# A recurrent attention and FP4 feed-forward kernel: the state update with plain keys stationary and W masked per batch

**Trace summary.** The page is one execution under the profiler, slowest core; times in us unless marked ns, Lnnn a source line. Parts: engine busy times, 40 slices in busy tenths (PEclk is TensorE's granted clock), DMA queues, the critical chain, the costliest instruction groups (busy, mean ns, idle before and its releaser), DMA issues.

```text
span 1543.2 us, 97724 instructions
## 1 busy us (share of the span) xinstructions
PE 1395.9 (90%) x44194; PEld 930.6 (60%) x44194; DVE 1232.8 (80%) x3229; ACT 764.8 (50%) x2387; POOL 942.7 (61%) x2060
## 2 busy tenths in 40 slices
PE   4689999999999999999999999999999999999886
PEld 2455666666666566666666666666666666666653
DVE  5778788888888888888888888878888888888863
ACT  4345455555555545544555554554555555545331
POOL 5665656666666666666666666656666666666420
PEclk9679999999999999999999999999999999999897
DMA  4232333333333332333333233333333333333310
GB/s 134 50 64 46 77 69 61 72 72 55 73 74 63 62 79 64 64 72 72 56 72 76 56 68 79 70 54 76 65 62 73 74 62 64 79 73 52 66 31 10
DMA packets 450817, 101.84 MB, mean 66 GB/s; under 512 B 407264, under 2 KB 433504, under 8 KB 450400
## 3 DMA queue, kind: packets, MB, share of 16 engines
q1 hardware_dynamic: 450400, 95.59, 31.2%
HBM read 53.59 MB, written 41.94 MB: 62 GB/s over the span
## 4 chain that ended last, share of the span: by engine, by line
PE 37%; POOL 34%; DVE 12%; issue 8%; ACT 6%; DMA 2%; SPq 1%; POOLq 0%; ACTq 0%; DVEq 0%
PE ps_f L1044 9%; PE ps_c L1051 6%; PE ps_qk L1011 5%; POOL newton L585 3%; POOL newton L584 3%; POOL newton L587 3%; PE ps_c L1193 3%; POOL prod L361 3%; POOL prod L367 2%; PE ps_qk L1031 2%; PE ps_tr L1025 2%; POOL pack L530 2%; PE ps_tr L1037 2%; POOL S_old L575 2%; POOL rn L588 2%
## 5 line engine op out<-in xcount | busy, mean ns | idle before, releaser
L1044 PE MATMUL ps_f<-wguT,xqT 128*128 128x512 f32 (+1 forms) x768 | 353.7, 584 | 15.3 <-ACT hqT L675 15.2
L1051 PE MATMUL ps_c<-wdT,hqT 128*128 128x256 f32 (+1 forms) x768 | 215.1, 408 | 1.2 <-ACT hqT L675 1.0
L1044 PEld LDWEIGHTS ps_f<-wguT,xqT 128*128 128x128 f32 x768 | 131.7, 191 | 107.0 <-issue 65.6
L367 POOL TENSOR_TENSOR prod<-ta,mid 128x64 f32<-128x64 f32 (+1 forms) x192 | 112.6, 604 | 114.8 <-DVE mid L1376 114.7
L584 POOL TENSOR_TENSOR newton<-ss,rn 128x32 f32<-128x32 f32 x192 | 90.0, 469 | 110.5 <-DVE rn L1614 100.5
L1051 PEld LDWEIGHTS ps_c<-wdT,hqT 128*128 128x128 f32 (+1 forms) x768 | 131.5, 190 | 39.4 <-issue 22.5
L1031 PEld LDWEIGHTS ps_qk<-KQ,S 32*32 32x32 f32 x8192 | 88.7, 108 | 110.2 <-issue 90.5
L1031 PE MATMUL ps_qk<-KQ,S 32*32 32x32 f32 x8192 | 107.4, 196 | 38.6 <-issue 36.6
L1193 PE MATMUL ps_c<-wprojT,oxT 128*128 128x512 f32 x256 | 134.2, 649 | 4.3 <-issue 2.8
L792 ACT ACTIVATE xn_a<-xa,ln_a 128x256 f32<-128x256 f32 x64 | 38.5, 601 | 199.7 <-POOL ln_a L522 199.7
L1025 PE MATMUL ps_tr<-W,ktm 32*32 32x32 f32 x8192 | 95.5, 196 | 29.8 <-issue 29.8
(11 more groups left out here) (172 smaller groups left out, 3361.0 us busy)
## 6 DMA issues: line engine op xcount, KB each, us to landing
gram_dram<-gram SPq DMA_DIRECT2D x64, 256.0 KB, 3.6
lane<-gram_dram SPq DMA_DIRECT2D x64, 256.0 KB
ta_dram<-ta SPq DMA_DIRECT2D x64, 256.0 KB, 3.3
tpa<-ta_dram SPq DMA_DIRECT2D x512, 32.0 KB, 2.3
xc<-in_x SPq DMA_DIRECT2D x64, 128.0 KB, 3.0
xa<-in_x SPq DMA_DIRECT2D x64, 128.0 KB, 3.3
out_dram<-outb SPq DMA_DIRECT2D x64, 128.0 KB
wprojT<-in_w_proj SPq DMA_DIRECT2D x1, 800.0 KB, 4.9
```

Of the source, the lines that this page charges most:

```text
L367: return eng.tensor_tensor(products(m, w), cells(o, o, (ROW, w), (1, w), (0, w)), y.unsqueeze(1).broadcast_to([P, w, w, w]), ALU.mult)
L1044: last = nc.tensor.matmul(FFN_BANKS[i][:, 0:hi - lo], xqT[:, c, :], wguT[:, c, lo:hi], start=(c == 0), stop=(c == KC - 1))
L1051: last = nc.tensor.matmul(ps_c1[:, 0:D], hqT[0:w, c, :], wdT[0:w, c, :], start=(c == 0), stop=(c == FC - 1))
```

**Old kernel.**

| | before |
|---|---|
| time, median of 3 | 1551.07 us |
| the profiled execution's own time | 1544.9 us |
| span of the profiled execution | 1543.2 us |
| TensorE (PE) busy | 1395.9 us (90%), 44194 matmul records |
| TensorE weight loads (PEld) | 930.6 us (60%) |
| VectorE (DVE) busy | 1232.8 us (80%) |
| ScalarE (ACT) busy | 764.8 us (50%) |
| GpSimd (POOL) busy | 942.7 us (61%) |
| granted TensorE clock, mean | 0.969 |
| chain that ended last | PE 37%, POOL 34%, DVE 12%, issue 8%, ACT 6% |

**Computes.**

```python
def step(S, inp):
    q_t, k_t, v_t, a_t, b_t = inp
    Sk = jnp.einsum('bhij,bhj->bhi', S, k_t)
    a = a_t[..., None, None]
    b = b_t[..., None, None]
    S = a * (S - b * Sk[..., :, None] * k_t[..., None, :]) + b * v_t[..., :, None] * k_t[..., None, :]
    o = jnp.einsum('bhij,bhj->bhi', S, q_t)
    return (S, o)
...
x = x + attention(_layernorm(x), Wqkv, Wg, bg, Wb, bb, Wout)      # q, k are L2-normalised per head
gate = fp4_linear(_layernorm(x), w_gate)
y = fp4_linear(_layernorm(x), w_up)
x = x + fp4_linear(_silu(gate) * y, w_down)
```

**Change tried.** The update keeps the plain decayed keys of a head pair stationary (32 by 32) and moves W, masked per batch, 64 columns for both batches: 32 matmuls per chunk in one piece, where there were 64 in two. ACT no longer masks the keys; it writes two masked copies of W straight from PSUM, beside the plain W that attend reads. The update's result moves from bank ps_tr to ps_c1, and with it the Gram matrix goes to ps_vg, the value and gate projection to ps_tr, the down projection to ps_vg, and the turned xn_a to ps_c0. The keys get a second buffer. The residual and decayed_gram move from VectorE to GpSimd, the 8-wide products whole_a and whole_c from GpSimd to VectorE. Every engine has a new order, with attend one turn later and one more turn in all.

```diff
-        kt = sb("kt", [P, D])
+        kt = sb("kt", [P, 2, D])
-        ktm = sb("ktm", [P, 2, D])
+        Wm = sb("Wm", [P, H8, 2, Q32])
...
-            def update(half):
-                for c, d, rows, cols in groups(half):
-                    pair = slice(c * Q32, (c + 1) * Q32)
-                    last = nc.tensor.matmul(ps_tr[rows, cols], ktm[rows, d, pair], W[rows, pair], start=True, stop=True)
+            def update(m):
+                for c in range(H8):
+                    for r in range(QUADS):
+                        last = nc.tensor.matmul(ps_c1[quad(r), c * 2 * Q32:(c + 1) * 2 * Q32], kt[quad(r), m & 1, c * Q32:(c + 1) * Q32],
+                                                Wm[quad(r), c].rearrange("p d e -> p (d e)"), start=True, stop=True)
...
+            def update_all(m):
+                pe.wait_ge(wm_ready, m + 1)
+                update(m).then_inc(updated, 1)
...
-            def masked_keys(m):
-                for d in range(2):
-                    last = nc.scalar.activation(ktm[:, d], kt[:], ACT.Identity, scale=pm[:, d:d + 1])
-                last.then_inc(ktm_ready, 1)
+            def mask_w(m):
+                act.wait_ge(w_done, m + 1)
+                for d in range(2):
+                    last = nc.scalar.activation(Wm[:, :, d], ps_qk[:, 0:D].rearrange("p (c e) -> p c e", c=H8), ACT.Identity,
+                                                scale=pm[:, d:d + 1])
+                last.then_inc(wm_ready, 1)
...
+            def residual(m):
+                nc.gpsimd.tensor_tensor(R[:], vb[:, m & 1], rg[:, KQ_K], ALU.add).then_inc(r_ready, 1)
+            def decayed_gram(m):
+                nc.gpsimd.tensor_tensor(by_step, lane[:, m & 1].rearrange("p s (k t) -> p s k t", k=2),
+                                 gam[:, 1:STEPS + 1].unsqueeze(2).broadcast_to([P, STEPS, 2, STEPS]), ALU.mult).then_inc(gram_decayed, 1)
+            def whole_a(m):
+                right_by_k(nc.vector, 0, 8).then_inc(whole_1, 1)
+            def whole_c(m):
+                left_by_k(nc.vector, 0, 8).then_inc(whole_3, 1)
...
             def turn(n):
-                at(n - 3, gate_up_2)
-                at(n + 1, gram_low)
-                at(n - 3, gate_up_0)
-                at(n - 1, solve_low)
-                at(n - 3, gate_up_1)
-                at(n - 1, spread_decays)
-                at(n - 1, solve_high)
-                at(n - 4, down_low)
-                at(n - 1, attend_low)
-                at(n - 4, down_high)
-                at(n - 1, attend_high)
-                at(n + 2, project_vg)
-                at(n - 1, turn_o)
-                at(n - 1, update_high)
-                at(n - 1, update_low)
-                at(n + 3, turn_xn_a)
-                at(n - 1, attention_out)
-                at(n, read_low)
-                at(n + 3, project_qk)
-                at(n, read_high)
-                at(n - 2, turn_xq)
-                at(n - 3, turn_hq)
-                at(n + 2, gram_high)
+                at(n - 2, attend_high)
+                at(n + 1, project_vg)
+                at(n - 2, attend_low)
+                at(n - 3, turn_xq)
+                at(n + 2, project_qk)
+                at(n - 1, read_high)
+                at(n - 2, turn_o)
+                at(n - 5, down_high)
+                at(n - 1, read_low)
+                at(n - 4, turn_hq)
+                at(n - 2, attention_out)
+                at(n + 1, gram_low)
+                at(n - 3, gate_up_1)
+                at(n - 1, spread_decays)
+                at(n + 1, gram_high)
+                at(n - 3, gate_up_0)
+                at(n - 1, solve_low)
+                at(n + 3, turn_xn_a)
+                at(n - 3, gate_up_2)
+                at(n - 1, solve_high)
+                at(n - 4, down_low)
+                at(n - 1, update_all)
...
-            for n in range(4, NT + 4):
+            for n in range(4, NT + 5):
```

More of the change, by code:

```diff
@@ L533, in masked, with newton_steps @@
                                                ALU.mult)
+            def newton_steps(m):
+                if at_an_end(m):
+                    pool.wait_ge(norms_ready, m + 1)
+                for i in range(NEWTON_STEPS):
+                    own.step(nc.gpsimd.tensor_tensor(newton[:], ss[:], rn[:], ALU.mult))
+                    own.step(nc.gpsimd.tensor_tensor(newton[:], newton[:], rn[:], ALU.mult))
+                    if i < NEWTON_STEPS - 1:
+                        own.step(nc.gpsimd.tensor_scalar(newton[:], newton[:], -0.5, 1.5, ALU.mult, ALU.add))
+                        own.step(nc.gpsimd.tensor_tensor(rn[:], newton[:], rn[:], ALU.mult))
+                nc.gpsimd.tensor_scalar(newton[:], newton[:], -0.5, 1.5, ALU.mult, ALU.add)
             def gates(m):
@@ L601, in head @@
                 rstd_of_a(2)
+                chunk_decays(0)
+                decayed_gram(0)
                 newton_steps(1)
                 gates(1)
+                eights_c(0)
+                key_ends(0)
                 pack_scales(1)
                 rstd_of_a(3)
[L606 to L611, removed]
+                residual(0)
                 newton_steps(2)
+                decayed_gram(1)
                 gates(2)
@@ L616, in head @@
                 chunk_decays(1)
-                whole_a(1)
-                whole_c(1)
+                rstd_of_a(4)
+                newton_steps(3)
                 key_ends(1)
                 state_decayed(0)
-                newton_steps(3)
+                decayed_gram(2)
+                gates(3)
+                chunk_decays(2)
+                pack_scales(3)
+                eights_c(2)
+                key_ends(2)
                 rstd_of_c(0)
-                gates(3)
-                pack_scales(3)
+                residual(1)
                 rstd_of_a(5)
[L626 to L629, removed]
                 state_decayed(1)
-                key_ends(2)
+                newton_steps(4)
+                chunk_decays(3)
+                gates(4)
+                decayed_gram(3)
+                pack_scales(4)
                 rstd_of_a(6)
-                newton_steps(4)
+                key_ends(3)
+                residual(2)
+                eights_c(3)
                 rstd_of_c(1)
-                gates(4)
-                eights_c(3)
-                pack_scales(4)
                 state_decayed(2)
[L639 to L644, removed]
+                decayed_gram(4)
             def turn(n):
+                at(n + 1, newton_steps)
                 at(n + 1, gates)
+                at(n, chunk_decays)
+                at(n + 3, rstd_of_a)
                 at(n + 1, pack_scales)
                 at(n, eights_c)
-                at(n, whole_a)
+                at(n - 2, rstd_of_c)
+                at(n - 1, residual)
                 at(n, key_ends)
-                at(n, whole_c)
-                at(n + 3, rstd_of_a)
                 at(n - 1, state_decayed)
-                at(n, chunk_decays)
-                at(n + 2, newton_steps)
-                at(n - 1, rstd_of_c)
+                at(n + 1, decayed_gram)
             head()
-            for n in range(4, NT + 4):
+            for n in range(4, NT + 5):
                 turn(n)
@@ L894, in head @@
-                keep_gc(0)
-                keep_kp(3)
+                squares(3)
+                keep_kp(3)
+                keep_gram(2)
+                keep_gc(0)
+                half_tanh(3)
+                decays(2)
+                mask_w(0)
+                key_decays(2)
+                normal_a(4)
+                keep_raw(3)
+                keep_w(0)
+                gu_a_magnitude()
                 keep_oT(0)
+                spread_a(5)
+                spread_c(0)
+                normal_c(0)
@@ new lines, in head @@
+                normal_a(5)
+                keep_gram(3)
+                mask_w(1)
+                keep_kp(4)
+                keep_gate_up_0()
+                keep_w(1)
+                keep_raw(4)
+                down_w_magnitude()
+                keep_gate_up_2()
+                decays(3)
+                keep_gate_up_3()
+                keep_gate_up_1()
+                spread_a(6)
+                keep_xnT(5)
+                keep_gate_up_5()
+                keep_gate_up_6()
+                half_tanh(4)
@@ L954, in turn @@
+                decays(4)
+                x_magnitude(1)
+                normal_a(6)
+            def turn(n):
+                at(n - 2, keep_w)
+                at(n + 2, keep_xnT)
+                at(n - 4, h_magnitude)
+                at(n + 1, half_tanh)
+                at(n + 3, spread_a)
+                at(n, key_decays)
+                at(n - 2, keep_oT)
+                at(n - 3, keep_xqT)
+                at(n + 2, squares)
                 at(n - 4, keep_hqT)
-                at(n + 3, spread_a)
@@ L968, in turn @@
-                at(n - 1, spread_c)
-                at(n + 1, key_decays)
+                at(n + 1, decays)
+                at(n - 3, silu)
```

(222 more changed lines are left out.)

1035 lines of the change are left out of this document (411 added, 624 removed).

**Predicted.** The prediction took TensorE to bound the kernel where the change acts. From 1551 us it took off 51 us for the shorter update and added 8 us for pipeline depth: 1508 us, range 1482 to 1540.

**Effect.** About level: a run takes 0.42% more time than it did.

| | before | after |
|---|---|---|
| time, median (20 runs each) | 1546.87 us | 1554.11 us |
| ratio, 95% interval | | 1.0042 [1.0028, 1.0056] |
| span of the profiled execution | 1543.2 us | 1549.0 us |
| period of a chunk, 300 to 1300 us | 22.69 us | 22.94 us |

The period is read from the decay scan, one per chunk. This is the view of that tile, between 300 and 1300 us, of before and then of after: count, shortest/median/longest duration in ns, start of the first and of the last.

A forecast was written before the change was run, and what follows sets the result against it.

The forecast's parts named there:

- time cut from the update's matmuls shortens the period almost one for one until another engine takes over: TensorE's update matmuls: 0.8 us a chunk saved was to take 51 us over 64 chunks off the time.
- The price of the cut: Update on TensorE: 0.56 us less busy time and 0.24 us less issue gaps, 0.8 us a chunk.
- The rest moves work between idle parts: Operations moved between VectorE and GpSimd: VectorE plus 0.2 us, to about 19 us of a 22 us period.
- The two 512-element products moved to VectorE: VectorE: each product to take about 0.65 us, while decayed_gram (0.68 us) and the residual (0.43 us) leave.
- decayed_gram and the residual R: Moved to GpSimd as a 512- and a 256-element product, to cost 1.1 and 0.6 us there.
- its busy time: TensorE's update: 64-column records at 14 ns with four groups overlapped, 0.9 us a chunk, saving 0.56 us.
- its gaps: TensorE's issue idle at the update: half of it to go, 0.24 us a chunk.
- The state's own path: Loop of state, read, residual, solve, masked W, update: claimed to keep TensorE work between its steps; no separate size given.
- The turn of extra depth: One more turn of pipeline depth at start and end, to cost about 8 us.
- The strongest way to end slower: In-order waits of 1 us a chunk on VectorE, twofold overlap saving nothing: about 1585 us; slower given 0.10.

**Why the forecast of 3% faster was wrong.**

The forecast was 1508 us from 1551 us; measured were 1554.11 us against 1546.87 us, 0.4% slower.

**Main cause.** The period of a chunk, 22.7 us before, was held by two bounds of nearly one length: TensorE's own work, and a loop between GpSimd and VectorE in which each waits for the other once per chunk (decay scan, norm guess, Newton steps, pack, inverse, decay scan). With the loop alone shortened, by leaving out the third Newton step, the period was 22.44 us; with the update's matmuls alone shortened it was 22.59 us. The change took 0.83 us a chunk off the update on TensorE and made the loop 22.94 us long. The new loop runs decayed_gram (the Gram matrix times the decays), Newton steps and pack on GpSimd (11.2 us), then VectorE's work from the norm sums to the next decay scan (11.6 us). It is shown by putting decayed_gram alone back on VectorE: 1486.36 us against 1544.33 us for the kernel before, ratio 0.9634 [0.9589, 0.9679], though VectorE got busier.

**The step that failed** was that time cut from the update's matmuls shortens the period almost one for one until another engine takes over. The price of the cut was right, the distance to the next bound was not looked up. With the new update alone in the old orders the kernel took 1540.45 against 1544.33 us, 4 us gained of 53 expected; its period fell by 0.10 us, to the loop of 22.6 us. With the third Newton step left out as well, so that both bounds were shorter, it took 1458.28 against 1550.99 us; leaving out the Newton step alone gave 1532.29 us. The warning stood on the profile's page of before: 34% of the chain that ended last was GpSimd and 12% VectorE, though GpSimd was busy for only 61%. In the trace of before the chain of waits runs along TensorE from 648 to 732 us, but ahead of that it goes round the loop, from decay scan to decay scan in 22.8 us (start, length, what):

```profile
615.20 0.72 DVE gam L1603
...
616.41 0.26 POOL newton L584
...
630.12 1.14 POOL prod L361
...
637.97 0.72 DVE gam L1603
```

TensorE's high busy share and one stretch of the chain that ran along TensorE were taken for the only bound.

**"The rest moves work between idle parts"** failed next, and it turned no gain into a loss. Idle time of an engine is no room for work that stands inside a loop. Placed on GpSimd, decayed_gram waited 204 us of every 1000 for the decay scan, and the Newton steps of the next chunk stood behind it in GpSimd's order, though they did not need the scan: in one round the norm guess that feeds them was done at 722.33 us, the scan at 728.03 us, and they began at 729.43 us. Counted by engine, GpSimd's work even fell, from 942.7 to 929.7 us. Not tried was decayed_gram kept on GpSimd but behind those Newton steps, so its place in the order and the engine that it runs on are not told apart. Nor is the share of two VectorE operations in the loop that were 1.0 us a chunk longer in the changed kernel (next paragraph) and short again once decayed_gram was back.

**Terms mis-sized.** The two 512-element products moved to VectorE were put at 0.65 us each, like a plain 512-element product; they took 1.02 and 1.08 us. VectorE's work grew by 1.6 us a chunk (18.7 to 20.3 us), not by 0.2 us. The moved operations account for 1.0 us of that (2.1 less 0.68 and 0.43); the rest comes mostly from two VectorE operations that did not change, but now ran beside GpSimd operations: tok (128x48) took 693 ns, from 209, and qx_r (128x256) 921 ns, from 419, while others got shorter. All four lie on VectorE's half of the loop. On GpSimd decayed_gram and the residual R took 1.27 and 0.72 us, not 1.1 and 0.6. With the two products back on GpSimd the kernel took 1522.46 us against 1544.33 us before: 0.64 of the 2.1 us a chunk came out, since VectorE then waited 1.3 us a chunk for the first of them.

**What held, in part by luck:** the update went from 1.94 to 1.11 us a chunk with its gaps, 0.83 us where 0.8 us was forecast. But its busy time fell by 0.37 us where 0.56 us was forecast (a record of 64 columns cost 17.2 ns, not 14 ns), and its gaps by 0.47 us where half of them, 0.24 us, was forecast: two errors cancelled. The state's own path (read, residual, solve, masked W, update) was expected to keep TensorE's work between its steps; TensorE waited 34.8 us of 1000 for R, 0.8 us a chunk, and 0.9 us once decayed_gram was back on VectorE. The turn of extra depth, put at 8 us without a row that shows it, shows no cost: the time outside 64 periods fell by 10 us.

**The strongest way to end slower** named waits in VectorE's new order, which was near, but counted them as lost throughput of a full engine and gave 1585 us. Its sum takes 0.4 us a chunk, which its own terms do not give (1 us of waits with nothing saved is 1551 + 64 + 8 = 1623 us). The reason fell: VectorE was not full, since with decayed_gram back on it, more work, the kernel was 4% faster than the changed one.

**What to carry to other kernels.**

Before pricing a cut on the busiest engine, measure the second bound: follow the chain over many periods, and where an engine at 60% busy holds a third of it, find the loop it is in, from one wait to the same wait a period later, and add up its round. Two bounds of nearly equal length hide each other, and only shortening both pays (here 0.3% and 1.0% alone, 5.8% together). A cheap probe is to leave a step out of one of them, as the third Newton step here. An operation may move to an idle engine only if nothing that stands behind it in that engine's order feeds the loop that it waits for.

**What the runs showed of the hardware.**

**Operations of GpSimd and VectorE last longer beside each other.** A short GpSimd operation can last as long as VectorE's operation beside it. The same 128x32 operation of the Newton steps (L540) took between 216 and 935 ns in the changed kernel (median 766). GpSimd's timeline of the changed kernel, and then VectorE's, of the same 4 us:

```profile
729.76 0.25 POOL L538 TENSOR_TENSOR newton<-newton,rn 128x32 f32<-128x32 f32 x1
730.10 0.88 POOL L540 TENSOR_SCALAR newton<-newton 128x32 f32<-128x32 f32 x1
...
732.06 0.78 POOL L538 TENSOR_TENSOR newton<-newton,rn 128x32 f32<-128x32 f32 x1
732.93 0.81 POOL L540 TENSOR_SCALAR newton<-newton 128x32 f32<-128x32 f32 x1
```

```profile
729.68 0.42 DVE L1440 TENSOR_TENSOR o_tok<-rg,ps_qk 128x256 f32<-128x256 f32 x1 [0.42 <-PE ps_qk L1001]
730.02 0.88 DVE L1316 SCALAR_TENSOR_TENSOR qh_r<-hid,qh_inv 128x704 f32<-128x704 f32 x1
...
731.78 0.95 DVE L1321 SCALAR_TENSOR_TENSOR qh_r<-qh_m,qh_r 128x704 f32<-128x704 f32 x1
732.77 0.89 DVE L1325 SCALAR_TENSOR_TENSOR qh_r<-qh_m,qh_r 128x704 f32<-128x704 f32 x1
```

VectorE's operations with two SBUF inputs end at 730.90, 732.73 and 733.66 us, GpSimd's operations just after, at 730.98, 732.84 and 733.74 us. The one at 729.76 us ran beside VectorE's L1440, which reads one of its two inputs from PSUM, and took 0.25 us.

It goes the other way too. VectorE's small operation that writes the tile tok (128x48, two SBUF inputs) took 0.73 us in 42 of the 45 rounds between 300 and 1320 us, each time starting just after GpSimd's R and ending just after it:

```profile
718.86 0.72 POOL L578 TENSOR_TENSOR R<-vb,rg 128x256 f32<-128x256 f32 x1
```

```profile
718.92 0.73 DVE L1560 TENSOR_TENSOR tok<-backT 128x48 f32<-128x48 f32 x1
```

In the other three rounds R started only after tok was done, and tok took 0.20 us. In the kernel with decayed_gram back on VectorE and in that with the two products back on GpSimd, where R never ran beside it, it took 0.19 to 0.21 us in all rounds; with two Newton steps 0.73 us in the 7 rounds beside R and 0.20 us in the 39 others. From tok to the next tok those three rounds lasted 22.23, 22.27 and 21.98 us, most of the others 22.9 to 23.2 us. The lengthening lies inside the changed loop; its share of the 22.94 us was not tried alone. The Trainium skill, GPSIMD Engine Reference, Key points, says that the two engines share SBUF interfaces, with contention for VectorE instructions that have two SBUF inputs; these rows agree. In one round of the changed kernel (706.4 to 712.6 us) five of the eleven Newton operations last 0.57 to 0.92 us, 4.0 us together; at 0.25 us each they would take 1.3 us, so about 2.7 us of the 11.2 us on GpSimd's half may be this, an estimate.

**An access pattern can make a VectorE product half as long again.** The two 8-wide products of the inverse, each 512 elements whose operands are read in broadcast patterns of three dimensions, took 1019 and 1083 ns on VectorE where other 512-element tensor_tensor operations took 691 to 724 ns in the same kernel. GpSimd's neighbourhood is not the reason for the second one: it ran from 721.09 to 722.16 us while GpSimd stood idle from 720.35 to 722.17 us. The Trainium skill, VectorE: DVE Perf Modes, TRN2 errata, gives 691 ns for a float32 tensor_tensor add of 512 elements; of the two others here, both multiplications, one took 691 and one 724 ns, and the 8-wide products took half as long again. Which part of the pattern costs it was not tried.

**Gaps of TensorE go with the number of small matmuls.** With the third Newton step left out, the "issue" gaps of TensorE before the read of the state fell from 35.4 to 3.4 us in 1000 when the update had half the instructions, although the read was the same. In the changed kernel's other order, with the same update of half the instructions, such gaps stood before attend's matmuls instead (19.8 us in 1000, none before the change). What fills those gaps the profile does not show, so a supply of instructions that falls behind in long bursts of small matmuls remains a guess.
